# Keys and values of two attentions projected ahead of time, between the units of the small layers, and read back from DRAM

### What does this kernel compute?

```python
# L2 and L3 alike, both called with xf_1 = xf_2 = ctx
def cross_attention(q_in, kv_in, wq, bq, wk, bk, wv, bv, wo, bo, bias_k, bias_v):
    qh = (q_in @ wq + bq).reshape(b, q_len, 16, 128)
    kh = (kv_in @ wk + bk).reshape(b, t, 16, 128)
    vh = (kv_in @ wv + bv).reshape(b, t, 16, 128)
    kh = concatenate([kh, bias_k], axis=1); vh = concatenate([vh, bias_v], axis=1)
    weights = softmax(einsum('bqhk,bthk->bhqt', qh, kh) / sqrt(128))
    return einsum('bhqt,bthk->bqhk', weights, vh).reshape(b, q_len, 2048) @ wo + bo
x = x + cross_attention(layer_norm(x), xf_1, ...)      # first attention
x = x + cross_attention(layer_norm(x), xf_2, ...)      # second attention
x = x + gelu(layer_norm(x) @ w_fc1 + b_fc1) @ w_fc2 + b_fc2
```

### What was edited?

Keys and values of the first attention (`a` = 0) of L2 and of L3 are now projected in the small layers' part: 128 jobs `kv` (2 layers, 8 pairs, 4 key jobs of 128x1024 halves and 4 value jobs each), one in a step from step 24 on, in steps without another job, five in six. A key job is evacuated by ScalarE with its bias, a value job by VectorE, each into one of four slots of 128x512 f32, which a DMA stores to `k_raw` or `v_raw` in DRAM; GpSimd splits the weights of these projections. In the first attentions the jobs `k` and `v` are gone from the list (`STEPS[0]`, where `pv` and `o` jobs also stand in another order, and the loop is unrolled by three); keys and values come back by DMA, ScalarE copies the high part from SBUF and GpSimd makes the low part, which VectorE made before. The second attentions keep their steps. The small MLP's weight loads and splits stand later, and the large MLP's weights are loaded during the second attention, since the first one uses their buffers for what is read back.

```diff
--- before.py
+++ after.py
@@ -138,6 +138,8 @@
 
     EXP_LN = "natural_log_exp_and_others"
     scr = nc.dram_tensor("scr", (B, 2, 32, 4, 4, S), F32).ap()
+    k_raw = nc.dram_tensor("k_raw", (2, PAIRS, 2, P, N), F32).ap()
...
@@ -189,11 +191,16 @@
     pace = sbt(small, "pace", [P, 8])
     pause_s = sbt(small, "pause_s", [P, 1])
     lns = sbt(small, "lns", [P, RT])
+    kv_more = sbt(small, "kv_more", [P, 2, BANK])
+    kv_pace = sbt(small, "kv_pace", [P, 8])
...
+    kvw = {k: [sbt(scope, f"kvw_{k}_{y}", [P, DT, 2 * BK], F32R) for y in ("hi", "lo")] for k in "kv"}
     scope.close()
     scope = ExitStack()
...
@@ -319,6 +331,16 @@
             if a < 2:
                 for i, kind in enumerate("kqv"):
                     side(e + QKV_AT[a] + 2 * i, kind, a + 1, b)
+    taken = {step for step, _, _ in side_pe}
+    KV_FROM, KV_STEPS = 24, []
+    for s in range(KV_FROM, U):
+        if s not in taken and (s - KV_FROM) % 6:
+            KV_STEPS.append(s)
+    KV = [(r, kind, i) for r in range(2 * PAIRS) for kind in "kv" for i in range(4)]
+    KV_STEPS = KV_STEPS[:len(KV)]
+    assert len(KV_STEPS) == len(KV), len(KV_STEPS)
+    for i, s in enumerate(KV_STEPS):
+        side(s, "kv", i)
     T0 = U + LV + 1
     for f in range(FT):
         side(T0 + f if f < 6 else T0 + f + 1, "g", 0, f)
@@ -333,14 +355,18 @@
     STEPS = T0 + 32
     JOB = {job: n for n, (_, _, job) in enumerate(side_pe)}
     PE_AT, ACT_AT, DVE_AT = {}, {}, {}
+    dve_step = -9
     for step, _, job in side_pe:
         PE_AT.setdefault(step, []).append(job)
         ACT_AT.setdefault(step + 1, []).append(job)
-        DVE_AT.setdefault(step + 2, []).append(job)
+        dve_step = max(dve_step, step + (1 if job[0] == "kv" else 2))
+        DVE_AT.setdefault(dve_step, []).append(job)
     HI_ORDER = [job for _, _, job in side_pe if job[0] in ("cturn", "xturn", "k", "q", "turn")]
     HI_N = {job: n + 1 for n, job in enumerate(HI_ORDER)}
     HLO_ORDER = [job for _, _, job in side_pe if job[0] == "turn"]
     HLO_N = {job: n + 1 for n, job in enumerate(HLO_ORDER)}
+    DVE_STEP = {job[1]: step for step, jobs in DVE_AT.items() for job in jobs if job[0] == "kv"}
+    W1_AT = KV_STEPS[-1] + 2
     G_ORDER = [job for _, _, job in side_pe if job[0] == "g"]
     N_TAIL = min(n for n, (step, _, _) in enumerate(side_pe) if step >= T0)
...
@@ -357,8 +383,18 @@
         SPREAD_AT.setdefault(step, []).append((a, b, w))
         ROOT_AT.setdefault(step + 1, []).append((a, b, w))
         NEWTON_AT.setdefault(step + 2, []).append((a, b, w))
+    M1_AT, M2_AT = 250, 244
     FIN_AT = {LASTU[x]: x for x in GROUPS}
     XB = {}
+
+    def kv_slot(i):
+
+        return hf[:, i % 4, :] if i % 4 < 2 else kv_more[:, i % 4 - 2, :]
+
+    def kv_free(eng, i):
+
+        if i >= 4:
+            eng.wait_ge(kv_st[i % 4], 16 * (i // 4))
 
     def w_cols(a, i):
         return 64 if a == 0 and i == 2 else D
...
+
+            def kv_out(i):
+                r, kind, b = KV[i]
+                l, p = divmod(r, PAIRS)
+                sp.wait_ge(ring_free, JOB["kv", i] + 1)
+                if kind == "k":
+                    x, h = divmod(b, 2)
+                    sp.dma_start(k_raw[l, p, x, :, h * BANK:(h + 1) * BANK], kv_slot(i)).then_inc(kv_st[i % 4], 16)
+                else:
+                    sp.dma_start(v_raw[l, p, :, 2 * b:2 * b + 2, :],
+                                 kv_slot(i).rearrange("p (r n) -> p r n", r=2)).then_inc(kv_st[i % 4], 16)
+
             sp.dma_start(ident[:], io["ident"]).then_inc(const_ld, 16)
             sp.dma_start(vec[:], io["vec"]).then_inc(vec_ld, 16)
             sp.dma_start(ctx_rows[:, 0:2, :], rows("ctx", 0)).then_inc(c_in[0], 16)
...
+                elif row[1] == "kvout":
+                    kv_out(row[2])
+                elif row[1] == "kvw":
+                    kv_weights(row[2], row[3])
...
                     mm = fc1(job, ps)
                 else:
                     mm = fc2(job, ps)
                 mm.then_inc(ring_full, 1)
+
+            def raw_job(i, ps):
+                r, kind, b = KV[i]
+                if b == 0:
+                    t.wait_ge(kvw_lo[kind], r + 1)
+                if i == 0:
+                    t.wait_ge(ring_free, JOB["cturn", B - 1] + 1)
+                wh, wl = kvw[kind]
+                if kind == "k":
+                    x, h = divmod(b, 2)
+                    c, w = slice(h * BANK, (h + 1) * BANK), slice(x * BK, (x + 1) * BK)
+                    n = 0
+                    for dt in range(DT):
+                        for lhs, rhs in hi_passes(wh[:, dt, w], wl[:, dt, w], ctx_hi[:, dt, c], ctx_lo[:, dt, c]):
+                            mm = nc.tensor.matmul(ps, lhs, rhs, start=(n == 0), stop=(n == 5))
+                            n += 1
+                    return mm
+                for q in range(2):
+                    c = slice((2 * b + q) * P, (2 * b + q + 1) * P)
+                    n = 0
+                    for dt in range(DT):
+                        for lhs, rhs in hi_passes(ctx_hi[:, dt, c], ctx_lo[:, dt, c], wh[:, dt, :], wl[:, dt, :]):
+                            mm = nc.tensor.matmul(ps[:, q * S:(q + 1) * S], lhs, rhs, start=(n == 0), stop=(n == 5))
+                            n += 1
+                return mm
 
             def project(job, ps):
...
@@ -701,9 +792,18 @@
                         e = nc.scalar.activation(thf[:, dt, :], ps[:, dt * S:(dt + 1) * S], ACT.Identity,
                                                  bias=vcol(f"L1_ln{a + 1}_b", dt), scale=vcol(f"L1_ln{a + 1}_s", dt))
                     e.then_inc(side_hi, 1)
+                elif kind == "kv" and KV[job[1]][1] == "k":
+                    r, _, b = KV[job[1]]
+                    l, p = divmod(r, PAIRS)
+                    ac.wait_ge(ring_full, n + 1)
+                    kv_free(ac, job[1])
+                    nc.scalar.activation(kv_slot(job[1]), ps, ACT.Identity,
+                                         bias=vcol("att", 2 * l * ATT_W + (2 * p + b // 2) * HEADV + 1)).then_inc(kv_hi, 1)
                 elif kind == "g":
...
@@ -797,6 +897,17 @@
             def weight_scale(a):
                 g.wait_ge(w_in[0], 16 * (a + 1))
                 nc.gpsimd.tensor_scalar(wst[:, 0], wst[:, 0], 1.0 / sqrt(HDS[a]), None, ALU.mult).then_inc(scaled, 1)
+
+            def kv_split(r, kind):
+                if r:
+                    g.wait_ge(ring_full, JOB["kv", 8 * r - 8 + (3 if kind == "k" else 7)] + 1)
+                else:
+                    g.wait_ge(ring_full, JOB["cturn", B - 1] + 1)
+                g.wait_ge(kvw_ld[kind], 16 * (r + 1))
+                hi, lo = kvw[kind]
+                nc.gpsimd.tensor_scalar(hi[:], stage[kind][:], 1.0, None, ALU.mult).then_inc(kvw_hi[kind], 1)
+                g.wait_ge(kvw_hi[kind], r + 1)
+                nc.gpsimd.tensor_tensor(lo[:], stage[kind][:], hi[:].bitcast(F32), ALU.subtract).then_inc(kvw_lo[kind], 1)
 
             def bias_rows(a, b):
...
@@ -871,6 +982,14 @@
                             g.wait_ge(max_done, end_of(*divmod(k - 2, B)) + 1)
                         nc.gpsimd.tensor_scalar(mask_add[:, k % 2], mask[:, k % 2], 1.0, 10000.0, ALU.subtract,
                                                 ALU.mult).then_inc(ma_ready, 1)
+                if s == KV_FROM - 2:
+                    kv_split(0, "k")
+                    kv_split(0, "v")
+                for r in range(1, 2 * PAIRS):
+                    if s == KV_STEPS[8 * r - 8 + 3] + 1:
+                        kv_split(r, "k")
+                    if s == KV_STEPS[8 * r - 8 + 7] + 1:
+                        kv_split(r, "v")
                 if s == 21:
...
@@ -921,6 +1040,14 @@
                                                            scalar=vcol(f"s{a}_b{kind}", m), in1=qk[:, x, m, :].bitcast(F32),
                                                            op0=ALU.add, op1=ALU.subtract)
                     e.then_inc(ring_free, 1)
+                elif kind == "kv":
+                    if KV[job[1]][1] == "k":
+                        v.wait_ge(kv_hi, job[1] // 8 * 4 + job[1] % 8 + 1)
+                        nc.vector.memset(kv_pace[:, job[1] % 8:job[1] % 8 + 1], 0.0).then_inc(ring_free, 1)
+                    else:
+                        v.wait_ge(ring_full, n + 1)
+                        kv_free(v, job[1])
+                        nc.vector.tensor_copy(kv_slot(job[1]), ps).then_inc(ring_free, 1)
                 elif kind == "v":
...
@@ -1182,26 +1315,40 @@
 
         return (hf if j < 2 else kf)[:, j % 2, :]
 
-    STEP = [
-        [("pv", 1, 0), ("k", 1, 0), ("v", 0)],
-        [("v", 1), ("k", 1, 1), ("key",)],
-        [("pv", 1, 1), ("q", 1, 0)],
-        [("o", 0), ("o", 1)],
-        [("pv", 0, 0), ("v", 2), ("q", 1, 1)],
-        [("o", 2), ("o", 3), ("v", 3)],
-        [("pv", 0, 1), ("k", 0, 0), ("q", 0, 0)],
-        [("k", 0, 1), ("q", 0, 1)],
+    STEPS = [
+        [
+            [("pv", 1, 0), ("key",)],
+            [("q", 1, 0)],
```

(161 more changed lines are left out.)

134 lines of the change are left out of this document (80 added, 54 removed).

### What does the profiler show before the change?

How to read it: one execution, slowest core, us unless ns; L and a number is a source line. 1 busy time by engine, 2 the same in 40 slices (tenths; PEclk the granted TensorE clock), 3 DMA queues, 4 the chain that set the end, 5 groups by cost and what they waited for, 6 DMA issues and landing times.

```text
span 2023.5 us, 41622 instructions
## 1 busy us (share of the span) xinstructions
PE 1846.2 (91%) x13220; PEld 1613.4 (80%) x13220; DVE 1407.4 (70%) x3923; ACT 1305.9 (65%) x3606; POOL 651.7 (32%) x777
## 2 busy tenths in 40 slices
PE   4989888887889999979999997999999989999988
PEld 3766666665779999968999986889999869999977
DVE  3888898987366666666666667666666666666655
ACT  3988899998266666646666664366666556666642
POOL 2122243333133333423333331043333423333311
PEclk7999999999899999999999999999999999999999
DMA  5632334431110001000010000101000101001000
GB/s 147 161 83 70 82 86 124 116 99 39 45 37 22 21 21 41 21 22 22 22 41 21 21 27 10 51 22 40 24 21 21 43 1 43 22 21 41 6 1 22
DMA packets 74448, 89.97 MB, mean 44 GB/s; under 512 B 9265, under 2 KB 67265, under 8 KB 74306
## 3 DMA queue, kind: packets, MB, share of 16 engines
q1 hardware_dynamic: 74306, 88.21, 15.4%
HBM read 74.54 MB, written 13.63 MB: 44 GB/s over the span
## 4 chain that ended last, share of the span: by engine, by line
PE 61%; DVE 7%; ACT 4%; issue 1%; POOL 0%; ACTq 0%
PE PS L1459 17%; PE PS L1475 9%; PE PS L1488 9%; PE PS L1399 8%; PE PS L1373 8%; PE PS L1388 5%; PE PS L1564 2%; PE PS L1446 2%; DVE vr_lo L1901 1%; ACT vr_hi L1617 1%; DVE gb_lo L2019 1%; DVE gb_hi L2030 1%; PE PS L1493 0%; DVE kf L1847 0%; DVE nmaxb L1934 0%
## 5 line engine op out<-in xcount | busy, mean ns | idle before, releaser
L1638 ACT ACTIVATE shared<-PS,nmaxb 128x257 f32<-128x257 f32 x512 | 238.6, 473 | 79.9 <-DVE nmaxb L1934 79.8
L734 ACT ACTIVATE pr<-sm,nmax 128x256 f32<-128x256 f32 x512 | 253.6, 499 | 24.9 <-DVE nmax L1048 24.6
L1767 POOL TENSOR_TENSOR shared<-shared,rsb 128x512 f32<-128x512 f32 x256 | 267.2, 1044 | 0.0
L1765 POOL TENSOR_TENSOR p_key<-shared,rsb 128x2 f32 (+1 forms) x256 | 49.7, 194 | 628.0 <-DVE rsb L1939 628.0
L1625 ACT ACTIVATE pT_hi<-PS 128x512 fp32r<-128x512 f32 x256 | 153.2, 599 | 146.2 <-PE PS L1388 144.9
L1912 DVE TENSOR_TENSOR pT_lo<-PS,pT_hi 128x512 fp32r<-128x512 f32 x256 | 174.8, 683 | 21.8 <-ACT pT_hi L1625 21.8
L619 PE MATMUL PS<-ident,pr 128*128 128x128 f32 x1024 | 161.7, 282 | 24.8 <-ACT pr L734 13.1
L606 PE MATMUL PS<-k_pad,q_st 128*128 128x256 f32 x512 | 125.1, 327 | 55.7 <-DVE nmax L1048 36.1
L1934 DVE TENSOR_REDUCE nmaxb<-PS 128x2 f32<-128x514 f32 x256 | 174.7, 683 | 0.1
L1475 PE MATMUL PS<-pT_hi,vr_hi 128*128 128x256 f32 x512 | 156.0, 305 | 14.0 <-DVE vr_lo L1901 8.8
L1887 DVE SCALAR_TENSOR_TENSOR kT_lo<-PS,bc,kT_hi 128x256 fp32r<-128x256 f32 x256 | 112.1, 479 | 72.4 <-ACT kT_hi L1609 71.8
(11 more groups left out here) (255 smaller groups left out, 6074.4 us busy)
## 6 DMA issues: line engine op xcount, KB each, us to landing
scr<-qk SPq DMA_DIRECT2D x96, 128.0 KB, 2.4
q_st<-scr SPq DMA_DIRECT2D x96, 128.0 KB, 2.5
k_pad<-scr SPq DMA_DIRECT2D x128, 64.0 KB
stage_k<-in_wk SPq DMA_DIRECT2D x32, 256.0 KB, 3.5
stage_q<-in_wq SPq DMA_DIRECT2D x32, 256.0 KB, 4.1
stage_v<-in_wv SPq DMA_DIRECT2D x32, 256.0 KB, 4.3
stage_o<-in_wo SPq DMA_DIRECT2D x32, 256.0 KB, 2.7
k_pad<-scr SPq DMA_DIRECT2D x128, 32.0 KB
```

Of the source, the lines that this page charges most:

```text
L734: e = nc.scalar.activation(pr[:, i % 4, qt * S:(qt + 1) * S], sm[:, i % 3, qt * S:(qt + 1) * S], ACT.Exp, bias=nmax[:, i % 4, qt:qt + 1], ...
L1638: e = nc.scalar.activation(pb[:, sl, qt, 0:S + 1], PS[:, 2 * (s % 2) + qt, 0:S + 1], ACT.Exp, bias=nmaxb[:, sl, qt:qt + 1], accum_out=sumb ...
L1767: nc.gpsimd.tensor_tensor(pb[:, sl, :, 0:S], pb[:, sl, :, 0:S], rsb[:, sl, :].unsqueeze(2).to_broadcast([P, 2, S]), ALU.mult).then_inc(nor ...
```

### What were the times without the change?

| what | value |
|---|---|
| median of 3 runs | 2029.83 us (2028.86 to 2030.03) |
| the profiled execution's own time | 2025.28 us |
| its span in the trace | 2023.5 us |
| TensorE matmul busy | 1846.2 us (91%), 13220 matmuls |
| VectorE busy | 1407.4 us (70%) |
| ScalarE busy | 1305.9 us (65%) |
| GpSimd busy | 651.7 us (32%) |
| DMA | 89.97 MB, mean 44 GB/s |
| mean granted TensorE clock | 0.974 of full speed |

### What did the forecast say?

The prediction took TensorE to bound the large layers, with ScalarE and VectorE also nearly full in the small ones. 2030 - 150 saved + 90 paid = 1970 us; somewhat better gap filling gave 1966 us, range 1920 to 2020.

### Faster or slower?

Slower: a run takes 4.0% more time than it did.

The changed kernel takes 2114.03 us (median of 4 runs, 2108.64 to 2115.0) for 2029.93 us before: the ratio is 1.0405 with a 95% interval from 1.0383 to 1.0428. It is slower, where faster was forecast. The profiled execution took 2108.64 us, its span is 2106.9 us.

A forecast was written before the change was run, and what follows sets the result against it.

The forecast's parts named there:

- 150 us saved: First attentions of L2 and L3: of at most 179 us of TensorE matmuls removed, 150 us was taken as saved.
- 90 us paid: Small layers: of the 179 us of matmuls moved there, the 90 us that do not fill gaps lengthen this part.
- the sum of 1970 us: Whole kernel: 2030 - 150 + 90 = 1970 us, before somewhat better filling of the gaps gives 1966.
- The matmuls removed: First attentions: four value jobs and four key projections, 11.2 us, leave each of 16 pairs; 29 us of TensorE remain.
- so neither should bound: First attentions: ScalarE (25 us of a 40 us pair) and GpSimd (eight more splits a pair) should not bound.
- about 80 us that the jobs can fill: Small layers, 24 to 560 us: TensorE's leftover of 0.33 us a unit gives about 80 us of room.
- the tails of short groups: Small layers: tails of short matmul groups, which count as TensorE busy time, hide a little more of the jobs.
- The strongest way to the other side: Small layers without slack pay the full 179 us, first attentions give back only 120 us: 2089 us; slower had chance 0.11.
- The chain meant there: First attentions: the chain from scores through GpSimd then holds them, so they give back only 120 us.
- The stores and reads: Small layers' stores, 34 MB, add about 65 GB/s to 97 and should pass beside the rest.

### Why was the prediction wrong?

The forecast was 1966 us, from 150 us saved in the first attentions of L2 and L3 and 90 us paid in the small layers. Measured were 2114 us: 63 us saved and 147 us paid. The second is the lengthening of the small layers' 256 units (a unit is four heads of one batch or their part), among which the 128 early projections of keys and values stand, called jobs below. Both terms were wrong, by 87 and by 57 us, which together is the 144 us between the sum of 1970 us and the measured time.

**The main cause: in the first attentions the values read back were split too late in the queues of ScalarE and GpSimd, and TensorE stood for them.** The matmuls removed were priced rightly, at 11.2 us a pair of heads, which leaves 28.8 of 40 us: with the waits gone the pairs follow each other at 28.2 to 28.4 us. The step that failed is "so neither should bound, but queues of engines this full will not hide everything; I take 150 us". It compared the busy shares of the engines (ScalarE 25 us and TensorE 29 us a pair) and put a lump sum on the rest. No engine did bound by its load, as forecast, but the order in the queues did. The split of a value into a high part (ScalarE) and a low part (GpSimd) stood one step ahead of the product that needs it, and behind other work in the same queues. One such piece of work was the split of the query weights, for which ScalarE stood 1.9 us, since their load was issued behind a read that itself waited for GpSimd. TensorE stood 1.5 and 2.3 us a pair ahead of the products with the values, 30.9 of its 42.3 us of idle time in one attention of 273.1 us.

With the load of the query weights issued first, and nothing else changed, the kernel took 2091.7 us in place of 2114.0. With the values split one step earlier as well (and one half of the second head's keys two steps later) it took 2018.5 us, and a first attention took 227 to 229 us in place of 273 and 279. That is 80 us less than before the change for each of the two, 160 us together: the 150 us were in the change, and its order of waits gave 96 of them away. The change is slower by this order; with the other order it is 0.5% faster (0.9937 to 0.9970 of before), because the small layers' 147 us are still paid.

**The low clock is part of that price.** After the wait of 2.3 us the matmuls of 256 columns start 0.21 us apart and not 0.12 us, for some 2.7 us, and the windows of 5 us there show a granted clock of 0.79 and 0.87. Of the 45.7 us between a first attention of the changed kernel and one with the waits gone, 31.2 us are idle time of TensorE and 14.5 us are the same matmuls taking longer (230.8 for 216.3 us busy, granted clock 0.94 for 0.99). The Trainium skill, in "TensorE: Matmul & The Clock Gate", section "HAM oscillation — how this bites in real kernels", tells of a kernel where waits of TensorE for loads bring the clock down again in every tile. This trace agrees in kind, though here the wait is for a split: behind such a wait the clock dipped in five pairs running, from 809 to 945 us. It did not dip in every pair: the wait of 2.31 us that ended at 776.39 us left it at full speed.

**The room for the early jobs in the small layers was half of what the forecast took, and a job cost more there.** Here the second step failed: "From 24 to 560 us that is about 80 us that the jobs can fill". The forecast took 179 us of jobs, of which 80 us should fill TensorE's idle time (0.33 us a unit, from 24 to 560 us) and some 9 us the tails of short groups; 90 us were left to pay. But the jobs stand in units 24 to 217 alone. In the kernel before, that is the stretch from 77.6 to 409.9 us:

```profile
77.62:409.89 332.27, 286.63 (x2419) 214.48 (x2419) 286.91 (x1274) 303.98 (x1045) 99.48 (x83) 0.98 0.38 101
```

TensorE was idle 45.6 us there (332.27 - 286.63), not 80. The forecast's time began 54 us ahead of this stretch and ended 150 us behind it (77 us of that behind the last unit), and the idle time of a unit was taken from one window (300 to 500 us, 2.08 us a unit), while units 64 to 80 lasted 1.50 us each. And a job takes 1.51 us from its first matmul to the start of what follows it, the mean of all 128 in the trace of the changed kernel, 192.9 us together and not 179. The stretch grew by 144.5 us, from 332.3 to 476.8, so 48 us of the jobs were absorbed and not 89. That is where the 57 us come from: 14 us from the price of a job, 41 us from the room, and 3 us outside the stretch (rounded).

TensorE's old busy time in the stretch and the jobs' time together make 479.5 us (286.6 + 192.9), which is within 1% of the measured 476.8. The waits say the same. ScalarE's copy of the transposes, which had waited 8.1 us for TensorE in this stretch, waited 62.4 us with the jobs in it (before, and changed):

```profile
ACT pt L723 <- PE PS L619: 8.1, 14, 1.2
```

```profile
ACT pt L823 <- PE PS L710: 62.4, 62, 3.3
```

So in the changed kernel TensorE holds this part, and the jobs lengthen it by three quarters of their own time. Two early jobs of neighbouring steps show how, with no gap of TensorE between them: they start 2.08 us apart (300.67 and 302.75 us), 1.48 us of job and 0.60 us of scores and transposes, and the product with the values comes on top every fourth unit. Units 64 to 80 last 2.46 us each now, with 12 early jobs among them.

**What taking the jobs apart showed.** It was not the evacuations: with each cut to 8 of 512 columns the 256 units of the small layers took 593.7 us for 591.0. With the jobs' matmuls cut to a sixth the units took 529.9 us, 61 us less. But with both cuts they still took 516.6 us, 73 us more than before the change, and 507.0 or 502.7 us with the stores or the weight splits cut as well. So the matmuls hold the steps of the changed kernel, but half of the lengthening is still there when they are nearly gone, with 128 almost empty jobs in the pipeline. Which wait holds it then stays open.

**The strongest way to the other side** had both halves of what happened: the small layers paying in full (179 us; it was 147), and the first attentions giving back less (120 us; it was 63) through a chain by GpSimd. The chain meant there was the one from the scores; the one found was the splits of the values. The prediction gave this side a chance of 0.11, and states nothing for that beside the busy shares of the engines.

**Point by point.** The stores and reads passed, as forecast: with the stores cut, in the kernel with nearly empty jobs, the units gained 10 us, and the reads back did not hold an attention of 227 us at 82 GB/s. The second attentions did not move (304.4 us before and after in L2, 303.4 and 303.5 us in L3). The transition between small and large layers did not either (84.3 and 82.5 us).

### What carries over to other kernels?

When work is taken off the bounding engine, the next bound need not show in any engine's busy share. Lay the new inputs out along the queue of each engine on their way (issue of the load, high part, low part, product), and see that each stands far enough ahead of its use (one step was too few for the values here, two were enough) and behind nothing that waits for something else; a few entries in a table of steps and one line in the issuing queue were worth 96 us. The order has to be tried: when the keys of the next pair went one step later along with it, the kernel was slower than all others (2129.6 us). And when a job is put into a pipeline, take as room only the idle time of the steps in which it stands, and price it as it runs there: TensorE's old busy time plus the jobs' own came within 1% of the new length.

### What did the hardware show that was not expected?

- Waits of TensorE of 2.3 us, once in a pair of 34 us, were followed by the lower level of the clock (1.2 of 2.4 GHz) for part of the time after, in five pairs one after the other, and not in the one before them; the average was 0.94 over the attention. In the 5 us from 805 us, with the wait in them, TensorE was busy 2.40 us.
- Taking matmuls away lowered the clock. In the stretch of the early jobs it was 0.93 with one or two matmuls a job and short evacuations, and 1.00 with all matmuls. The Trainium skill, in "TensorE: Matmul & The Clock Gate", section "What's actually happening", says that the lower clock is the default and that activity lifts it; this trace agrees.
- ScalarE does nothing past an instruction that waits: in 1.89 us of waiting for the query weights it did none of the work behind it, though the values it split only at 806.27 us had landed with those it split at 801.84. The Trainium skill, in "TensorE: Matmul & The Clock Gate", section "Architectural detail: the array is 16× 32×32, not 1× 128×128", calls its queue strictly first in, first out, and the trace agrees.
